# One block for both norms, the cross-attention and the slot chain of a decoder layer

**Trace summary.** The page is one execution under the profiler, slowest core; times in us unless marked ns, Lnnn a source line. Parts: engine busy times, 40 slices in busy tenths (PEclk is TensorE's granted clock), DMA queues, the critical chain, the costliest instruction groups (busy, mean ns, idle before and its releaser), DMA issues.

```text
span 1089.9 us, 12036 instructions; the slowest of 8 cores (1068.2 to 1089.9 us)
## 1 busy us (share of the span) xinstructions
PE 782.6 (72%) x4478; PEld 418.1 (38%) x4478; DVE 316.8 (29%) x847; ACT 248.8 (23%) x536; POOL 155.5 (14%) x137
## 2 busy tenths in 40 slices
PE   4988898996686799998884655465446545645887
PEld 1676676775446455446431111111111111111334
DVE  2534464564446357524210000000000000000015
ACT  1545555565222545314000000000000000000103
POOL 0035464563443010000000000000000000000101
PEclk9998898898796989999996687668767766777798
DMA  9599999999939911248999999999999999999981
GB/s 269 159 285 317 301 279 292 325 278 319 314 93 324 313 33 47 93 161 290 301 332 348 348 348 345 352 348 345 348 352 349 345 345 346 352 342 346 338 290 44
DMA packets 55449, 309.50 MB, mean 284 GB/s; under 512 B 6928, under 2 KB 7312, under 8 KB 46432
## 3 DMA queue, kind: packets, MB, share of 16 engines
q1 hardware_dynamic: 54528, 305.59, 84.9%
q10 hardware_dynamic: 864, 3.15, 0.9%
HBM read 267.82 MB, written 40.89 MB: 283 GB/s over the span
## 4 chain that ended last, share of the span: by engine, by line
PE 23%; another core or an unknown queue 16%; DMA 7%; SPq 2%; DVE 2%; issue 0%; ACT 0%; ACTq 0%; DVEq 0%
PE d_ps_u L1660 14%; PE d_ps_p L1690 6%; DMA next_wg<-in_e_Wg 4%; DMA keep<-in_e_W 3%; SPq L1625 2%; PE d_ps_y L1698 1%; DVE ctx L1831 1%; DVE ctx L1812 1%; PE d_ps_t L1670 1%; PE d_ps_q L1751 0%; PE d_ps_q L1676 0%; PE d_ps_u L1738 0%; PE d_ps_t L1745 0%; PE d_ps_u L1762 0%
## 5 line engine op out<-in xcount | busy, mean ns | idle before, releaser
L622 POOL TENSOR_SCALAR a_sc<-a_sc,a_inv 128x512 f32<-128x512 f32 x64 | 101.7, 1590 | 110.1 <-DVE a_inv L545 104.1
L1812 DVE COPY ctx<-d_ps_u 128x512 f32<-128x512 f32 x16 | 11.1, 691 | 337.0 <-PE d_ps_u L1660 337.0
L1990 POOL TENSOR_TENSOR tok<-tok,first_wg 128x512 f32<-128x512 f32 x4 | 4.9, 1265 | 629.6 <-DMA first_wg<-in_c_bo 629.6
L1927 ACT ACTIVATE ctx<-d_ps_u 128x512 f32<-128x512 f32 x16 | 9.6, 597 | 303.8 <-PE d_ps_u L1660 303.8
L1690 PE MATMUL d_ps_p<-first_w,ctx 128*32 128x512 f32 x256 | 43.4, 840 | 35.3 <-DMA first_w<-in_e_W 33.6
L1660 PE MATMUL d_ps_u<-next_wg,first_hT 128*32 128x512 f32 x256 | 41.7, 811 | 37.5 <-DMA next_wg<-in_e_Wg 37.5
L1660 PE MATMUL d_ps_u<-first_wg,first_hT 128*32 128x512 f32 x256 | 41.7, 810 | 35.6 <-DMA first_wg<-in_e_Wg 35.6
L1690 PE MATMUL d_ps_p<-keep,ctx 128*32 128x512 f32 x256 | 41.2, 792 | 33.9 <-DMA keep<-in_e_W 32.2
L430 ACT ACTIVATE a_stage_q<-rows_sums 128x640 f32<-128x640 f32 x64 | 45.0, 704 | 87.6 <-PE rows_sums L293 83.3
L1660 PE MATMUL d_ps_u<-first_w,first_hT 128*32 128x512 f32 x256 | 43.5, 842 | 29.9 <-DMA first_w<-in_e_W 28.8
L1660 PE MATMUL d_ps_u<-next_w,first_hT 128*32 128x512 f32 x256 | 42.5, 824 | 29.5 <-DMA next_w<-in_e_W 28.7
(11 more groups left out here) (246 smaller groups left out, 1311.9 us busy)
## 6 DMA issues: line engine op xcount, KB each, us to landing
first_w<-in_e_W SPq DMA_DIRECT2D x15, 4096.0 KB, 66.1
first_wg<-in_e_Wg SPq DMA_DIRECT2D x8, 4096.0 KB, 66.6
next_w<-in_e_W SPq DMA_DIRECT2D x7, 4096.0 KB, 66.4
next_wg<-in_e_Wg SPq DMA_DIRECT2D x7, 4096.0 KB, 65.9
keep<-in_e_W SPq DMA_DIRECT2D x6, 4096.0 KB, 66.7
band_q<-a_stage_q SPq DMA_DIRECT2D x64, 272.0 KB, 10.2
band_k<-a_stage_k SPq DMA_DIRECT2D x64, 272.0 KB, 11.7
a_rk<-band_k SPq DMA_DIRECT2D x16, 1072.0 KB, 14.5
```

Of the source, the lines that this page charges most:

```text
L622: pool.tensor_scalar(sc[i % SC][:, :], sc[i % SC][:, :], inv[:, i:i + 1], None, ALU.mult).then_inc(sem["a_normed"], 1)
L1812: dve.tensor_copy(pre[:, 1, :], ps_u[:, 1, :]).then_inc(sem["d_pre_g"], 1)
```

**Old kernel.**

| what | us |
|---|---|
| median of 3 runs | 1093.87 |
| profiled execution, its own time | 1091.71 |
| its span on the slowest core | 1089.9 |
| busy: TensorE, VectorE, ScalarE, GpSimd | 782.6, 316.8, 248.8, 155.5 |
| spans of the cores, mean clock granted | 1068.2 to 1089.9, 0.838 to 0.854 |

**Task.**

```python
x = layernorm(x + layernorm_gb(selfattn(x) @ Wo + bo + x))   # 16 heads, relative position tables
x = layernorm(x + xattn(x, ctx))                             # 16 heads of 64, causal mask
#   xattn: q = x Wq + bq; k, v from ctx; softmax(mask(q k^T) / 8) v; concatenated @ Wo + bo
x = layernorm(x + ffn(x))
#   ffn: o = slots + mha(slots, x, x)        16 slots against 512 rows
#        o = o + W2_e (silu(h W1_e) * silu(h Wg_e)), h = layernorm(o), one expert e per slot (16 x 12 MB)
#        out = mha(x, o, o)
```

**Modification.** The three blocks between self-attention and experts become one, with one set of semaphores and no barrier inside. In the last quad of the self-attention the x rows are loaded into free room of `keep` and the slot query weights into the room of `xT` (now `tok`); GpSimd adds the bias and a part of beta there. Cross-attention's softmax is divided before the turning, by GpSimd, row block by row block; `inverses`, the spreading and the scaling are gone. The first pair's scores start before the fourth tile is turned. The products with Wo of the last three pairs are ordered by row tile, and the second norm's operations follow each tile. Buffers move: the second score room and q, k, v tiles of the pairs lie in `next_wg`. The experts' block and the set of expert weights loaded early (w1, wg and half of w2 of the first expert, half of w1 of the second) stay.

```diff
 # self_attention, SP: last quad, after the five loads of the norm's constants
+                sp.wait_ge(sem["a_v_ready"], QUADS)
+                settle()
+                for t in range(T4):
+                    sp.dma_start(kept(keep, 2)[:, t, :], dr["x"](t)).then_inc(sem[f"na_x_in{t}"], 16)
+                sp.dma_start(tok, dr["d_wq"]).then_inc(sem["na_dwq_in"], 16)
 # self_attention, GpSimd: after its last norm
+            pool.wait_ge(sem["na_const_in"], 80)
+            pool.wait_ge(sem["a_kv_ready"], 4 * QUADS)
+            for t in range(T4):
+                add_bo(t)                     # h = x + bo
+            pool.tensor_tensor(x[:, 0, :], x[:, 0, :], beta, ALU.add).then_inc(sem["na_xg"], 1)
...
-PAIRS_SUMMED = PAIRS - 1
+PAIRS_SUMMED = PAIRS - 3
...
 # TensorE, start of the joint block
+            for t in range(3):
+                project_rows(t)
+            queries()
+            project_rows(3)
+            turn_first(0)
+            key_bias()
+            first_query(0)
+            folded(0)
+            for t in (1, 2):
+                turn_first(t)
+                first_query(t)
+            pe.wait_ge(sem["b_const_in"], 48)
+            scores(0, 0)
+            turn_first(3)
+            first_query(3)
+            folded(1)
 # TensorE, the pairs
             for n in range(PAIRS):
                 for i in range(NP):
...
-                    if i == 4 and inside(n - 3):
-                        inverses(n - 3)
                     if inside(n - 1):
                         turn(n - 1, i)
...
 # TensorE, end of the pairs
+            for n in range(3, PAIRS_SUMMED):
+                for t in range(T4):
+                    project(n, t)
+            context(last)
+            pe.wait_ge(sem["d_w1_in0"], 16)
+            for t in range(3):
+                project_last(t)               # pairs 5, 6, 7 of one row tile
+            turn_second(0)
+            project_last(3)
+            turn_second(1)
+            for t in range(T4):
+                slot_scores(t)
+                if t + 2 < T4:
+                    turn_second(t + 2)
+                elif t + 2 == T4:
+                    fill(2, 128)
 # turn(n, i)
-                pe.wait_ge(sem["b_exped"], NP * n + i + 1)
+                pe.wait_ge(sem["b_normed"], NP * n + i + 1)
 # VectorE, per pair: spread, cx_scale are gone; the reciprocals by halves
-                    if half == 0 and inside(n - 1):
-                        invert(n - 1)
+                    if half == 0 and inside(n - 1):
+                        invert(n - 1, 4)
+                    if half and inside(n):
+                        invert(n, 0)
 # ScalarE: bias straight from PSUM
-                act.activation(cx2[:, n, :], ps_c[:, :], ACT.Copy).then_inc(sem["b_cx_raw"], 1)
...
+                act.activation(cx2[:, n, :], ps_c, ACT.Identity, bias=b_cols[:, n, 1:2]).then_inc(sem["b_cx_out"], 1)
 # GpSimd, joint block
+            def norm(n, i):
+                if i % 4 == 0:
+                    pool.wait_ge(sem["b_inverse"], 2 * n + i // 4 + 1)
+                    settle()
+                pool.tensor_scalar(sc[n % 2][i][:, 0:width(i)], sc[n % 2][i][:, 0:width(i)], inv[n % 2][:, i:i + 1], None, ALU.mult)\
+                    .then_inc(sem["b_normed"], 1)
...
+            for n in range(PAIRS):
+                for i in range(NP):
+                    norm(n, i)
+                    if i == 4 and 2 <= n < 2 + T4:
+                        bias_tok(n - 2)
 # program
-            run(first_norm, NA_SEMS, ...)
-            run(cross_attention, B_SEMS, ...)
-        run(second_norm_and_slots, F_SEMS, ...)
+        run(norms_and_cross_attention, M_SEMS, keep, ctx1, tok, tokT, first, next_w1, next_wg, rows_sums, last=NEXT_SEMS)
```

More of the change, by code:

```diff
@@ L658, in folded_queries, with pair_rows, slot_weights, norms_and_cross_attention @@
     return ctx1[:, 0:2, :].rearrange("p a (k n) -> p (a k) n", n=HS)
-def first_norm(nc, dr, sem, keep, ctx1, tok, tokT, ready, first, next_w1, fold_cb, ps_o, ps_q):
+PAIRS = XH // 2
+NP = 2 * T4
+PAIRS_SUMMED = PAIRS - 3
+SCALE_B = float(KD) ** -0.5
+SB = NS
+SCALE_F = float(D) ** -0.5
+def pair_rows(next_w1):
+    return next_w1[:, 0:2, :].rearrange("p a (c n) -> p (a c) n", n=S)
+def slot_weights(next_w1, i):
+    return next_w1[:, i, :].rearrange("p (k n) -> p k n", n=E)
+def norms_and_cross_attention(nc, dr, sem, keep, ctx1, tok, tokT, first, next_w1, next_wg, rows_sums):
@@ L677, in first_norm @@
[L677 to L684, removed]
+            return ctx.enter_context(nc.sbuf_tensor("m_" + name, shape, dt))
@@ new lines, in norms_and_cross_attention @@
+        na_wo, _, gamma, beta, na_ident = norm_tiles(keep)
+        xg, h1 = kept(keep, 2), kept(keep, 3)
+        st1, st2 = sb("st1", [P, T4, 2, 11]), sb("st2", [P, T4, 11])
+        eps, table, cols = sb("eps", [P, 2]), sb("table", [P, 1]), sb("cols", [P, 3, K4])
+        fold_cb = sb("fold_cb", [P, 2])
+        b_cols = sb("b_cols", [P, XP, 2])
+        mx, sm, inv = ([sb(f"{n}{j}", [P, NP]) for j in range(2)] for n in ("mx", "sm", "inv"))
+        cx = sb("cx", [P, K4, SB])
+        slot_sm = sb("slot_sm", [P, 2, 3])
@@ L685, in first_norm @@
+        ns = sb("ns", [SB, 10])
+        d_wq, d_wkT = tok, slot_weights(next_w1, 3)
+        early = lambda c, n: next_w1[:, 0, c:c + n]
+        q, sqT = (early(c, K4 * NS).rearrange("p (k s) -> p k s", k=K4) for c in (0, 64))
+        qd = early(128, K4 * 64).rearrange("p (k h s) -> p k h s", k=K4, h=HQ)
         a = folded_queries(ctx1)
         QN = K4 * NS
[L687 to L774, removed]
@@ new lines, in norms_and_cross_attention @@
+        late_wq = kept(keep, 2, 2).rearrange("p (m a) (c n) -> p m (a c) n", m=XP, n=P)
+        wq = [at(0, 512 * n, 512).rearrange("p (c n) -> p c n", n=P) for n in range(2)] + [late_wq[:, n, :, :] for n in range(2, XP)]
+        kT = [at(2, 512 * i, S) for i in range(2)]
+        v_flat = [at(2, 1024 + 512 * i, S) for i in range(2)]
+        v = [tile.rearrange("p (t n) -> p t n", t=T4) for tile in v_flat]
+        qT = [at(3, 512 * i, S) for i in range(2)]
+        mask = at(3, 1024, S)
+        ident, hmask = first["ident"], first["hmask"]
@@ new lines, in _ @@
+            sp.dma_start(hmask, dr["hmask"]).then_inc(sem["na_hmask_in"], 16)
+            load_wq(0, "b_wq_in0")
+            sp.dma_start(d_wkT, dr["d_wkT"]).then_inc(sem["na_wkT_in"], 16)
+            load_k(0)
+            for tile, n in ((b_cols[:, :, :], "b_cols"), (mask, "mask"), (ident, "ident")):
+                sp.dma_start(tile, dr[n]).then_inc(sem["b_const_in"], 16)
+            load_wq(1, "b_wq_in1")
+            load_v(0)
+            load_k(1)
+            load_v(1)
+            sp.dma_start(first["w1"], dr["w1"](0)).then_inc(sem["d_w1_in0"], 16)
@@ L989, in _ @@
+            after("na_y", T4)
+            for n in range(2, PAIRS):
+                load_wq(n, "b_wq_in")
+            after("na_turned", T4)
+            sp.dma_start(wo, dr["nb_wo"]).then_inc(sem["b_wo_in"], 16)
             sp.dma_start(bias, dr["nb_bo"]).then_inc(sem["b_bias_in"], 16)
+            sp.dma_start(first["wg"], dr["wg"](0)).then_inc(sem["d_wg_in0"], 16)
             for n in range(PAIRS):
@@ L994, in _ @@
                     load_v(n)
-            sp.wait_ge(sem["b_q_ready"], PAIRS)
-            settle()
-            for i, n in ((2, "d_wv"), (3, "d_wo")):
-                sp.dma_start(kept(keep, i), dr[n]).then_inc(sem["f_end_in"], 16)
-            sp.wait_ge(sem["b_turned"], NP * (PAIRS - 1))
-            settle()
+            after("b_q_ready", PAIRS + 1)
+            for tile, n in ((wv, "d_wv"), (d_wo, "d_wo")):
+                sp.dma_start(tile, dr[n]).then_inc(sem["f_end_in"], 16)
+            after("b_biased", T4)
@@ L1296, in _, with project_rows, queries @@
         def _(pe):
-            def project(t):
+            def project_rows(t):
+                for k in range(ROWS_DONE, K4):
+                    mm = pe.matmul(sums[t], ctx1[:, k, t * P:(t + 1) * P], na_wo[:, k, :], start=False, stop=(k == K4 - 1))
+                mm.then_inc(sem["na_projected"], 1)
+            def queries():
+                pe.wait_ge(sem["na_dwq_in"], 16)
+                pe.wait_ge(sem["na_slots_in"], 32)
+                for m in range(K4):
+                    for k in range(K4):
+                        mm = pe.matmul(ps_slots[:, m * NS:(m + 1) * NS], d_wq[:, k, m * P:(m + 1) * P], sqT[:, k, :],
+                                       start=(k == 0), stop=(k == K4 - 1))
+                mm.then_inc(sem["na_q_ready"], 1)
@@ new lines, in key_bias, with folded @@
+            def key_bias():
+                pe.wait_ge(sem["na_qd"], 1)
+                for m in range(K4):
+                    mm = pe.matmul(ps_slots[64 * (m % 2):64 * (m % 2) + 64, QN + m // 2:QN + m // 2 + 1],
+                                   qd[:, m, :, :].rearrange("p h s -> p (h s)"), cols[:, 1, m:m + 1],
+                                   start=True, stop=True)
```

(135 more changed lines are left out.)

747 lines of the change are left out of this document (285 added, 462 removed).

**Forecast.** From about 490 us the expert weights fill the DMA engines, their start set by the blocks before. Gains of 16 (first norm), 5 (cross-attention) and 6 us (second norm) sum to 27, giving 1067 us, between 1054 and 1080.

**Outcome.** Slower: a run takes 0.78% more time than it did.

| what | before | after |
|---|---|---|
| median, us (20 runs each) | 1092.28 | 1097.91 |
| ratio, 95% interval | | 1.0078 (1.0051 to 1.0105) |
| profiled execution, its own time | 1091.71 | 1102.35 |
| its span on the slowest core | 1089.9 | 1100.6 |
| busy: TensorE, VectorE, ScalarE, GpSimd | 782.6, 316.8, 248.8, 155.5 | 787.7, 305.8, 245.6, 223.2 |

A forecast was written before the change was run, and what follows sets the result against it.

The forecast's parts named there:

- the first term, the first norm: Norm before cross-attention: x and query weights loaded earlier, first scores near 345 instead of 360.6 us; with the barrier, 16 us.
- Every microsecond saved ahead of the expert stream reaches the end: Blocks before the experts: DMA is full from about 490 us with the same bytes left, so earlier savings reach the end.
- The turned reciprocals, 5.3 us, leave a full TensorE: Cross-attention: TensorE is full at full clock; the turned inverses, 5.3 us busy, leave it, for a gain of 5 us.
- GpSimd's division, an estimated 7.8 us a pair: Cross-attention: division, 7.8 us a pair, stays under TensorE's 12 and should end before the last turns want it.
- The way to the slower side that was named: Cross-attention: chain exponent, reciprocal, division, turning outlasts TensorE's pair; eight pairs grow from 12 to 16 us, about 1100 us total.
- The second norm by row tile gains 6 us: After cross-attention: TensorE goes on by row tile into turns and slot scores; with the barrier of 1 to 3 us, 6 us.
- GpSimd's five additions at the end of self-attention cost nothing: End of self-attention: the additions end about when GpSimd's last context does, so nothing is taken off the gain.

**Why the forecast was wrong.**

Forecast were 1067 us (1054 to 1080) and faster by more than 1% with a chance of 0.88; measured were 1097.91 against 1092.28, slower by 0.8%. The main cause: the joint block did not get shorter. From block start (the first work behind self-attention) to the experts' first product the mean core took 210.1 us, 2.7 more than the 207.4 before, where 27 less were forecast. What the block gained it gave back inside itself at three places, where an engine's program order or its code stands in the way; and self-attention, ahead of it, ended 6.3 us later in the profile. With the three places mended (ScalarE's order, one GpSimd addition, TensorE's code moved by 48 instructions) the block takes 193.8 us, 13.3 less than in an unaltered run beside it, and the total is 1.1% below that run's and 0.72% (0.31 to 1.12%) below the kernel before. The largest single miss is the first term, the first norm: 16 us forecast, none measured at the second pair's scores.

- **Every microsecond saved ahead of the expert stream reaches the end.** This held. The experts' stage took 530.4 us before and 531.2 after, and the 13.3 us that the three mended places take off ahead of it show as about 12 in the total.
- **The first scores come 16 us earlier, as x and the query weights are loaded earlier.** This step failed by its size and by the event it looked at. The loads do gain: with them put back alone the second pair's scores come 10.6 us later. But against before the first pair's scores were 7.2 us earlier and the second pair's not at all (46.6 us after block start, 46.5 before). The sum counted load and products, and took the tiles as 10 us for all four. ScalarE runs in order, and its copies of a turned tile, of the folded slot queries and of the first pair's queries, two of which wait for a TensorE granted 0.61 and 0.50 of its clock, stand ahead of the fourth tile's root (the square root of its variance, which its norm needs): that tile's variance was ready at 344.7 us and its root began at 351.83. With the root moved ahead of the query copy, the second pair's scores came at 39.9 us, of which 2.7 were given back by the next two pairs. The first scores were the wrong mark, since the second pair needs the fourth tile. The other 9 or so of the 16 us did not come even so. The sum had no term for TensorE's own work in this stretch, at its clock there: with the three places mended it is busy 31.0 of the 39.7 us to the second pair's scores, at a mean granted clock of 0.85 (before 35.1 of 46.5, at 0.76), and 16 us less than before would leave 30.5 us for everything. What sets the rest was not tried.
- **The turned reciprocals, 5.3 us, leave a full TensorE; GpSimd's division, an estimated 7.8 us a pair, stays under the 12 that TensorE needs.** The reciprocals' turns did leave and GpSimd's work does fit beside TensorE's, but the gain did not come. The divisions measured 8.6 us a pair, near the estimate. But the sum left out what else the diff puts into that chain: four additions of a bias, 1.27 us each, between the fifth and the sixth division of the third to sixth pair. And GpSimd's total is not what counts, as it can't start before the reciprocals: it waits some 2.3 us for them in each pair, and TensorE's last turns waited for the last division. Four steady pitches (from one pair's scores to the next) took 48.1 us instead of 45.8. With the additions one division earlier, in that wait, they took 43.3. The way to the slower side that was named, exponent, reciprocal, division and turning as the longer chain, is the one that came about, but at a small part of its price: the pitch went from 11.44 to 12.02 us on one core and not from 12 to 16.
- **The second norm by row tile gains 6 us.** Right in kind, and at 3 to 5 us somewhat smaller. From the last product with Wo to the last slot score one core took 9.9 us instead of 13.1, the mean core 10.1 instead of 14.0. Up to the slot mix the mean core took 2.9 us less, 59.4 instead of 62.3. But in this profile the products with Wo ran at a granted clock of 0.89 to 0.93 on cores 4 to 7 (0.98 to 1.00 on the others), and in four later profiles with the same code there it took 57.1 to 57.5 us.
- **GpSimd's five additions at the end of self-attention cost nothing.** The additions did not hold up the block: they ended 2.6 to 6.9 us ahead of its start, self-attention's last product 1.1 us ahead. The term that is missing is that of the loads beside them. Block start came 6.3 us later. With the loads and additions put back, the end of the last quad (the last four heads) took 33.6 us, as before, against a mean of 35.6 in six profiles with them: some 2 us go with the early loads, among the quad's other reads. The remaining 3 to 4 us lie ahead of the last quad's last read and are there with the loads put back too. Their cause stays open. They may be scatter: block start falls between 313.9 and 320.1 us in the six profiles with one and the same self-attention, and only one profile of the kernel before (310.9) stands against them.
- **What had no term in the sum: the slot chain after the mix, +5.2 us.** Its work is the same as before, but its code lies elsewhere in TensorE's program. Of a run of 128 tiny products the last two came 3.8 us late, TensorE's granted clock was 0.70 behind the stop, and the next eight products took 5.20 instead of 3.61 us. With 48 or 84 more instructions ahead of it (small filling products for large) the stop was gone on all 8 cores and the stage took 21.7 and 22.3 us (21.4 before). The 84 instructions cost as much ahead of the mix as they saved behind it, the 48 about 1 us.

The terms, before the total: 6.3 (self-attention) + 0.1 (to the second pair's scores) - 0.1 + 2.3 - 1.9 (pairs) - 2.9 (second norm) + 5.2 (slot chain) + 0.8 (experts) = 9.8 us; the mean spans of these two profiles differ by 10.3 us, the totals of all runs by 8.5.

**What to carry to other kernels.**

When a load or a step is moved earlier, follow the next user of the last tile, not of the first, and read each engine's program order from there: an in-order engine that copies for TensorE holds up the small root behind it. When work moves to an idle engine, lay out its whole chain for one period, with the instant its inputs arrive and every other instruction in it; the busy sum alone says nothing. And a block whose code is unchanged can still slow down by moving: compare its stage in both traces first, and where an "issue" wait stands in a run of very short instructions, move the code before explaining it by data.

**What the runs showed of the hardware.**

- A run of 128 products of 16 columns goes through TensorE in 1.27 us, and 256 instructions (weight loads and products) with it. Where the next piece of program (0.02 MB on the instruction queue) started only 1.8 to 4.1 us after the run's first product, TensorE stood 2.8 to 5.1 us ahead of the last two. Of the Trainium skill, the page "Runtime: NRT & Kernel Launch", section "Instruction fetch mechanics", says that instructions come in blocks of 16 KiB, 256 of them, by the sequencer's own DMA queue while the engine runs, and that crossing a block is "mostly hidden". The packet's size agrees; here it was not hidden on seven of eight cores, and the measurement decides.
- A filling product of 48 columns costs TensorE as much as one of 128. As the trace counts them, those of 48 columns took 114 ns each (5.46 us by 48) and started 0.11 us apart, and so did those of 128 columns beside them (0.61 us for four); those of 384 columns, eight times as wide as 48, took 350 ns (2.10 us by 6).
- In one and the same program the stop stands on some cores and not on others: seven of eight in the first profile, six of eight in the second, 33 of 40 in the five profiles in which TensorE's code lies at the same place there. So a stop of this kind shows as scatter between cores. Without the stop the piece of program starts 2.3 to 4.0 us ahead of the run, with it 1.8 to 4.1 us after the run's start; what decides between the two is not shown.
